# Graph attention: one diagonal addition per row tile in an unrolled GpSimd program, one buffer of raw flips, one of output rows

## The edit

The steps and the slots of the adjacency chunks stay. GpSimd adds the identity only to the chunk of each tile that holds the diagonal, and for the others waits for the load and raises the same semaphore without an operation; for that its program, whose middle rounds were one loop body, is written out with loops of two rounds each. The low part of a flip is made one step earlier (DMA_PARTS 12, was 13), `flip_parts` has two buffers and `flip_raw` and `rows_att` one each (they had one, two and two). SyncE therefore waits for the subtraction of the chunk before ahead of the next four loads, and loads the x1 rows of one tile only when those of the tile before are stored, behind the flip loads of steps 1 and 5. VectorE turns and flips after the mask, and not ahead of it, in the last step of each tile, and the final normalization stands in step 2 of 8, was 3.

```diff
-    PE_AV, DMA_FLIP, DMA_PARTS, DMA_AV = 10, 8, 13, 14
+    PE_AV, DMA_FLIP, DMA_PARTS, DMA_AV = 10, 8, 12, 14
...
-        flip = sb("flip_parts", [P, 2, CH], F32R)
-        flip_raw = sb("flip_raw", [P, 2, CH], F32)
+        flip = sb("flip_parts", [P, 2, 2, CH], F32R)
+        flip_raw = sb("flip_raw", [P, CH], F32)
         q = sb("q", [P, FT, 2, 2 * P], F32R)
-        strip = sb("strip", [P, (2 * NC - 1) * P], BF16)
         mx, sums = sb("mx", [P, 2, NC], F32), sb("sums", [P, 2, NC], F32)
         mrow, nmax = sb("mrow", [P, 2, 1], F32), sb("nmax", [P, 2, 1], F32)
         rsum, rinv = sb("rsum", [P, 2, 1], F32), sb("rinv", [P, 2, 1], F32)
         tick = sb("tick_att", [P, 1], F32)
-        rows = sb("rows_att", [P, 2, D], F32)
...
             def store(n, s):
                 sp.wait_ge(fin_ready, n + 1)
-                sp.dma_start(out[ds(n, 1), :, :].rearrange("o p n -> (o p) n"), rows[:, s, :])\
+                sp.dma_start(out[ds(n, 1), :, :].rearrange("o p n -> (o p) n"), rows[:, :])\
                     .then_inc(out_sent[s], 16)
             def bounce_out(k, j):
...
             def bounce_in(k, j, turnover):
                 i = PPB * k + j
-                if not is_static(k) or i >= 2:
-                    sp.wait_ge(flipped_lo, i - 1)
+                if not is_static(k) or i >= 1:
+                    sp.wait_ge(flipped_lo, i)
                 sp.wait_ge(z_out[j % Z], 16 * (PPB // Z * k + j // Z + 1))
                 for b in range(Q):
                     if turnover and b == Q - 1:
                         sp.wait_ge(out_sent[j // 4], 16 * k)
-                    sp.dma_start(flip_raw[b * B:(b + 1) * B, j % 2, :].rearrange("k (a e) -> k a e", a=Q),
+                    sp.dma_start(flip_raw[b * B:(b + 1) * B, :].rearrange("k (a e) -> k a e", a=Q),
                                  z_dram[j % Z, :, :].rearrange("(a k) (b e) -> b k a e", a=Q, b=Q)[b])\
-                        .then_inc(z_back[j % 2], 16)
+                        .then_inc(z_back, 16)
             def eight(k):
                 for j in range(PPB):
                     i = PPB * k + j
-                    turnover = j in (2, 6) and (not is_static(k) or k >= 1)
+                    turnover = j in (1, 5) and (not is_static(k) or k >= 1)
                     bounce_out(k, j)
                     if not is_static(k) or 1 <= i < PAIRS - PPB + 1:
                         sp.wait_ge(weighted, 2 * i)
                         adj_load(i + PPB - 1, (j - 1) % PPB)
+                    if turnover:
+                        store(2 * k - 2 + j // 4, j // 4)
                     bounce_in(k, j, turnover)
                     if turnover:
-                        x1_load(2 * k + j // 4, j // 4)
-                    if j in (1, 5) and (not is_static(k) or k >= 1):
-                        store(2 * k - 2 + j // 4, j // 4)
+                        x1_load(2 * k - 1 + j // 4, 1 - j // 4)
             eight(0)
             with sp.Fori(1, NT // 2 - 1) as k:
                 eight(k)
             eight(NT // 2 - 1)
             store(NT - 2, 0)
+            sp.wait_ge(out_sent[0], 16 * NT // 2)
+            x1_load(NT - 1, 1)
             store(NT - 1, 1)
             for s in range(2):
                 sp.wait_ge(out_sent[s], 16 * NT // 2)
...
         def _(pool):
             AHEAD = 2
-            def diag(k, s, ahead):
-                p, s = k + (s + ahead) // BODY, (s + ahead) % BODY
+            def ready(k, s, ahead, lowest):
+                p, lowest, s = k + (s + ahead) // BODY, lowest + (s + ahead) // BODY, (s + ahead) % BODY
                 u, c = s // NC, s % NC
+                first = TPB // 2 * c
                 pool.wait_ge(adj_in[s // 2], 16 * (p + 1))
-                col = s * CH + (p % 2) * (2 * P) + u * P
-                off = (NC - 1 - c) * P + (p // 2) * P
-                at = adj[:, :, :].rearrange("p c n -> p (c n)")[:, ds(col, P)]
-                nc.gpsimd.tensor_tensor(at, at, strip[:, ds(off, P)], ALU.add).then_inc(diag_added, 1)
-            def step(k, s):
+                if first <= lowest < first + TPB // 2:
+                    at = adj[:, :, :].rearrange("p c n -> p (c n)")[:, ds(s * CH + (2 * (p - first) + u) * P, P)]
+                    nc.gpsimd.tensor_tensor(at, at, ident[:, :], ALU.add).then_inc(adj_ready, 1)
+                else:
+                    if first <= lowest + TPB // 2 < first + TPB // 2 or (c == 0 and lowest >= 4):
+                        pool.wait_ge(adj_ready, BODY * p + s)
+                    pool.sem_inc(adj_ready, 1)
+            def step(k, s, lowest):
                 if live(k, s, 8):
                     t = BODY * k + s - 8
                     a = (s - 8) % BODY
                     pool.wait_ge(exp_done, t + 1)
                     nc.gpsimd.tensor_tensor(pm[:, slot(a), :], pm[:, slot(a), :], adj[:, a, :], ALU.mult)\
                         .then_inc(weighted, 1)
-                if live(k, s, -AHEAD):
-                    diag(k, s, AHEAD)
                 if not of_pe(s, DMA_PARTS) and live(k, s, DMA_PARTS):
                     i = nth(k, s, DMA_PARTS)
                     b = (s - DMA_PARTS) // 2 % 2
                     pool.wait_ge(flipped_hi, i + 1)
-                    nc.gpsimd.tensor_tensor(by_run(flip[:, LO, :]), raw_runs(b), by_run(flip[:, HI, :]).bitcast(F32),
+                    nc.gpsimd.tensor_tensor(by_run(flip[:, b, LO, :]), raw_runs(),
+                                            by_run(flip[:, b, HI, :]).bitcast(F32),
                                             ALU.subtract).then_inc(flipped_lo, 1)
+                if live(k, s, -AHEAD):
+                    ready(k, s, AHEAD, lowest)
                 if s % NC == 1 and of_tile(k, s, 3):
                     n, r = 2 * k + s // NC - 3, 1 - s // NC
                     pool.wait_ge(veps_ready, n + 1)
                     nc.gpsimd.tensor_tensor(rstd[:, r, :], veps[:, r, :], keep["neg_half"][:, :], ALU.pow)\
                         .then_inc(rstd_ready, 1)
-            nc.gpsimd.memset(strip[:, :], 0.0).then_inc(zeroed, 1)
-            pool.wait_ge(zeroed, 1)
-            mid = strip[:, (NC - 1) * P:NC * P]
-            nc.gpsimd.affine_select(out=mid, in_=mid, compare_op=ALU.not_equal, fill=1.0, base=0,
-                                    pattern=[[-1, P]], channel_multiplier=1).then_inc(strip_ready, 1)
-            pool.wait_ge(strip_ready, 1)
             for s in range(AHEAD):
-                diag(0, s, 0)
-            walk(pool, step)
+                ready(0, s, 0, 0)
+            for k in range(4):
+                for s in range(BODY):
+                    step(k, s, k)
+            for first in range(4, NT // 2 - 2, 2):
+                with pool.Fori(first, first + 2) as k:
+                    for s in range(BODY):
+                        step(k, s, first)
+            for k in range(NT // 2 - 2, NT // 2 + 2):
+                for s in range(BODY):
+                    step(k, s, k)
         @block.scalar
         def _(act):
...
                     nc.scalar.activation(turned[:, HI, :], turnP[:, :], ACT.Copy).then_inc(turned_hi, 1)
                 if not of_pe(s, DMA_PARTS) and live(k, s, DMA_PARTS):
                     i = nth(k, s, DMA_PARTS)
-                    j = (s - DMA_PARTS) // 2 % PPB
-                    uses = (PPB // 2) * k + ((s - DMA_PARTS) // 2) // 2
-                    act.wait_ge(z_back[j % 2], 16 * Q * (uses + 1))
-                    if not is_static(k) or i >= 1:
-                        act.wait_ge(dma_av_done, i)
-                    nc.scalar.activation(by_run(flip[:, HI, :]), raw_runs(j % 2), ACT.Copy).then_inc(flipped_hi, 1)
+                    b = (s - DMA_PARTS) // 2 % 2
+                    act.wait_ge(z_back, 16 * Q * (i + 1))
+                    if not is_static(k) or i >= 2:
+                        act.wait_ge(dma_av_done, i - 1)
+                    nc.scalar.activation(by_run(flip[:, b, HI, :]), raw_runs(), ACT.Copy).then_inc(flipped_hi, 1)
             q_high(0, 0)
             q_high(0, 1)
...
                     nc.vector.transpose(adj[:, a, :].rearrange("p (b g r) -> p g b r", b=Q, g=Q),
                                         pm[:, slot(a), :].rearrange("p (g b r) -> p g b r", b=Q, g=Q))\
                         .then_inc(flipped, 1)
+            def step(k, s):
+                if is_static(k) and k == 0 and s < NC - EARLY:
+                    xt_low(s)
+                if s % NC != NC - 1:
+                    turning(k, s)
                 if s % NC == 0 and of_tile(k, s, 2):
                     n, r = 2 * k + s // NC - 2, s // NC
...
                     dve.wait_ge(x1_in[r], 16 * k)
                     dve.wait_ge(pe_av_done, NC // 2 * (n + 1))
                     dve.wait_ge(dma_av_done, NC // 2 * (n + 1))
-                    nc.vector.scalar_tensor_tensor(out=rows[:, r, :], in0=accP[r][:, 0:D], scalar=rinv[:, r, :],
-                                                   in1=rows[:, r, :], op0=ALU.mult, op1=ALU.add)\
```

(38 more changed lines are left out.)

## What the kernel has to compute

```python
def gc(x, adj, W):
    return jnp.concatenate([x, adj @ x], axis=1) @ W

def L0(x, adj, W1, W2):
    return relu(gc(relu(gc(x, adj, W1)), adj, W2))

def L1(x, S, W, U):
    S = S + eye(4096)
    h = x @ W
    scores = where(S > 0, h @ U @ h.T, -inf)
    att = softmax(scores, axis=-1) * (S > 0)
    return (S * att) @ h

x = layernorm(x + L0(x, adj, W1, W2))
out = layernorm(x + L1(x, adj, W, U))
```

## Baseline

| | before |
|---|---|
| median of 3 runs | 1702.02 us |
| profiled execution, its own time | 1701.33 us |
| its span in the trace | 1699.5 us |
| granted TensorE clock, mean | 0.995 of full speed |
| PE busy | 1647.4 us (97%) |
| VectorE busy | 1091.8 us (64%) |
| ScalarE busy | 755.1 us (44%) |
| GpSimd busy | 654.2 us (38%) |
| masks, L1059, VectorE | x256, 688 ns each |
| weighting, L914, GpSimd | x256, 1342 ns each |
| low part of a flip, L922, GpSimd | x128, 1331 ns each |
| high part of a flip, L984, ScalarE, between 1200 and 1400 us | x32, 629 ns each |
| diagonal additions, L907, GpSimd, between 1200 and 1400 us | x62, 472 ns each |
| PE busy between 1300 and 1400 us | 98.07 us |
| VectorE, ScalarE, GpSimd busy there | 72.79, 42.90, 75.88 us |

### Profiler output for the unedited kernel

The page is one execution under the profiler, slowest core; times in us unless marked ns, Lnnn a source line. Parts: engine busy times, 40 slices in busy tenths (PEclk is TensorE's granted clock), DMA queues, the critical chain, the costliest instruction groups (busy, mean ns, idle before and its releaser), DMA issues. The chain is left out here.

```text
span 1699.5 us, 28711 instructions
## 1 busy us (share of the span) xinstructions
PE 1647.4 (97%) x8272; PEld 1375.7 (81%) x8272; DVE 1091.8 (64%) x2484; ACT 755.1 (44%) x1462; POOL 654.2 (38%) x715
## 2 busy tenths in 40 slices
PE   8999999999999999999889999999999999999996
PEld 6888888888888888888768888888888888888875
DVE  5555445555565666656666777777776777776774
ACT  5555444445543444434424434434444444444443
POOL 0000000000000000000257777777787787787785
PEclk9999999999999999999999999999999999999998
DMA  7655555556555555556555555555555555555542
GB/s 285 216 201 193 185 189 187 178 194 217 192 191 188 203 204 200 188 192 204 179 182 167 166 186 169 170 179 168 174 181 163 179 172 171 181 170 172 180 154 91
DMA packets 173561, 312.80 MB, mean 184 GB/s; under 512 B 19280, under 2 KB 101200, under 8 KB 173520
## 3 DMA queue, kind: packets, MB, share of 16 engines
q1 hardware_dynamic: 166608, 299.70, 53.8%
q10 hardware_dynamic: 6912, 12.59, 2.0%
HBM read 261.88 MB, written 50.33 MB: 184 GB/s over the span
## 5 line engine op out<-in xcount | busy, mean ns | idle before, releaser
L423 DVE TENSOR_TENSOR adj_parts<-adj_raw,adj_parts 128x512 fp32r<-128x512 f32 x512 | 349.9, 691 | 305.1 <-ACT adj_parts L275 304.5
L275 ACT ACTIVATE adj_parts<-adj_raw 128x512 fp32r<-128x512 f32 x512 | 320.9, 631 | 390.0 <-PE aggP L561 380.5
L914 POOL TENSOR_TENSOR pm<-pm,adj 128x512 f32<-128x512 f32 x256 | 343.4, 1342 | 187.3 <-ACT pm L969 187.2
L252 POOL TENSOR_TENSOR rstd<-veps,neg_half 128x1 f32<-128x1 f32 x32 | 18.0, 563 | 803.1 <-DVE veps L506 803.1
L1059 DVE CUSTOM_DVE_ANT_0 pm<-scoreP,bias 128x512 f32<-128x512 f32 x256 | 176.2, 688 | 143.9 <-PE scoreP L1101 142.4
L976 ACT ACTIVATE turned<-turn_att 128x512 fp32r<-128x512 f32 x128 | 76.8, 600 | 344.4 <-PE turn_att L1143 344.4
L969 ACT ACTIVATE pm<-pm,nmax 128x512 f32<-128x512 f32 x256 | 182.6, 714 | 99.4 <-DVE nmax L1068 99.4
L1116 PE MATMUL accP<-node_x,flip_parts 128*128 128x512 f32 x512 | 198.5, 421 | 22.3 <-POOL flip_parts L922 22.2
L559 PE MATMUL aggP<-adj_parts,node_x 128*128 128x512 f32 x512 | 201.6, 394 | 7.8 <-DVE adj_parts L423 7.8
L1099 PE MATMUL scoreP<-node_h,q 128*128 128x512 f32 x512 | 202.6, 396 | 1.2 <-DVE q L994 1.2
L559 PE MATMUL aggP<-adj_parts,node_h 128*128 128x512 f32 x512 | 202.3, 395 | 0.0
(11 more groups left out here) (140 smaller groups left out, 2803.3 us busy)
## 6 DMA issues: line engine op xcount, KB each, us to landing
adj_raw<-adjT SPq DMA_DIRECT2D x256, 512.0 KB, 3.4
adj<-adjN SPq DMA_DIRECT2D x128, 512.0 KB, 3.5
zd<-adj SPq DMA_DIRECT2D x128, 256.0 KB, 2.1
flip_raw<-zd SPq DMA_DIRECT2D x512, 64.0 KB, 2.1
src_raw<-xT SPq DMA_DIRECT2D x8, 512.0 KB, 4.1
h1T<-outT ACTq DMA_DIRECT2D x8, 512.0 KB, 3.6
src_raw<-h1T SPq DMA_DIRECT2D x8, 512.0 KB, 5.2
rows<-x_rows SPq DMA_DIRECT2D x32, 128.0 KB, 3.9
```

The source lines that it names most:

```text
L275: return nc.scalar.activation(out, value, ACT.Copy)
L423: return nc.vector.tensor_tensor(out, value, high.bitcast(F32), ALU.subtract)
L914: nc.gpsimd.tensor_tensor(pm[:, slot(a), :], pm[:, slot(a), :], adj[:, a, :], ALU.mult)\
```

## Forecast, written ahead of the run

The prediction took TensorE to bound the attention stage. Stalls of 61 to 77 us from late x1 loads, less 20 to 25 us of flip waits gained, gave plus 36 to 57 us: 1740 us, range 1688 to 1764.

## Timing with the edit

The kernel now needs 3.2% more time.

The changed kernel took 1755.32 us, the median of 4 runs (1754.47 to 1756.36), against 1701.21 us for the kernel before (1700.07 to 1702.59). The ratio is 1.0318, with a 95% interval from 1.03 to 1.0336: 54 us more.

The account below looks back on a forecast made before the run.

Parts of the forecast that it names:

- TensorE sets the pace: Attention stage: TensorE is busy for about 98% of each 100 us; its smaller and larger flip waits total about 25 us.
- The waits for flipped parts go: TensorE's attention-stage waits for GpSimd's flip subtraction, 21.2 us in 21 waits, should go: minus 20 to 25 us.
- x1 lands 2.2 us after VectorE wants it: Per attention tile, x1 queued behind four flip loads lands at 1301.3, where VectorE read it at 1299.06: 2.2 us stall.
- TensorE stalls for 1.9 to 2.4 us in each of 32 tiles: Turning ends at 1305.5, TensorE wants it at 1303.11: 2.4 us per tile, up to 0.5 less; 61 to 77 us.
- The sum of plus 36 to 57 us: Whole kernel: 61 to 77 us of TensorE stalls over 32 tiles, less the 20 to 25 gained on flip waits.
- The other side: x1 lands before VectorE needs it, slack absorbing the wait; only the gain is left, about 1680 us; faster: chance 0.17.

## Afterwards

### Why the prediction was right, and where a term was off

The main cause of the 54 us is the x1 load that comes too late in nearly every row tile, because two buffers were given up together. With one buffer of output rows the load of a tile's x1 rows can only follow the store of the tile before and stands behind four flip loads in SyncE's queue; with one raw flip buffer those loads, and the four ahead of the store, wait for GpSimd's subtraction of the chunk just before. VectorE then waited for x1 27 times, 84.6 us in all. The low parts of turned chunks that it makes behind this wait came late, TensorE waited 52.1 us for them, and behind most of the longer waits it ran at half its clock for a few us. With the second row buffer put back in the changed kernel the time fell from 1755.3 to 1688.4 us, and with the second raw flip buffer put back, and still one row buffer, to 1687.3 us; one row buffer in the kernel before cost 4.5 us. So neither buffer alone does it, and with either one put back the rest of the change takes 13 to 14 us off the kernel before. The turning behind the last mask makes the late load dearer: with it alone put back ahead of the mask, and both buffers still given up, the kernel took 1723.8 us, 22 above the kernel before.

- **TensorE sets the pace, and each wait of it counts.** Right. Its waits rose by 35.2 us and its busy time by 18.8, together the growth of the span to within 1 us.
- **The waits for flipped parts go, minus 20 to 25 us.** Right in kind, too large in size. That wait fell from 22.3 to 5.3 us over the span. Where x1 was in time, with the second row buffer put back, the kernel took only 13.3 us less than before (1688.4 against 1701.8): TensorE's wait for flipped parts fell by 15.6 us there, but its waits for turned and weighted chunks rose by 6.6 and 1.0, so that 8.0 were left, and its busy time fell by 7.6. GpSimd's new program alone, in the kernel before, gave 7.6 us.
- **x1 lands 2.2 us after VectorE wants it, since its load stands behind flip loads that wait for a subtraction.** Right in mechanism: the load was issued 1.94 us behind the first flip load, as read from before, and the queue waited 148.8 us for subtractions between 1000 and 1600 us and 2.5 us for the store to land. The size was 3.1 us on average. In the tile that was looked at VectorE was ready 1.54 us after the subtraction ended, where the prediction had it about 2 us after; a mask bias ahead of the read took 0.55 us, where it had taken 1.12 in the tile that the prediction used. And VectorE went on 2.7 us after the issue of the load, where 2.2 were taken. What the prediction did not see is that the store is held up in the same way: with two raw flip buffers it goes out 2.4 us after the normalization (median), with one 4.3.
- **TensorE stalls for 1.9 to 2.4 us in each of 32 tiles, less where VectorE has idle time.** This is the step that was mis-sized. The stall was 2.0 to 2.8 us in every second tile only and 0.75 to 1.1 in the others, 1.6 us on average (52.1 us in 33 waits). In the others TensorE still has 1.4 us of matmuls for the next `q` to do, ahead of the turned products. In the tile with 2.24 us two errors cancelled: x1 was 0.9 us later than forecast, but TensorE wanted the turned part 4.7 us after VectorE was ready for x1 (1321.65 to 1326.39), and not 4.05 as in the tile of before (1299.06 to 1303.11), and the way from x1 to the end of the turning took 3.8 us, and not 4.2. The turning moved behind the last mask is part of the stall, as the 1723.8 us without it show.
- **The sum of plus 36 to 57 us.** That the measured 54 us lie in it is in part luck. TensorE's waits alone grew by 35.2 us, below its lower end, since the stalls were shorter than taken, by some 9 to 25 us over the tiles (61 to 77 forecast, 52.1 measured). The rest is a term that the prediction put at nothing: the clock. After the wait of 2.24 us TensorE worked for about 2.8 us at a granted clock of 0.50, and four pairs of products took 2.73 us there (1328.63 to 1331.36), where four of the same kind took 1.40 us (1320.22 to 1321.62) ahead of the wait. In the attention stage 16 waits were followed by a lower clock, and 2 in the kernel before; 14 times 1.33 us is 18.6 us as an estimate, and the busy time of TensorE rose by 18.8 us.
- **The other side, slack that absorbs the late load, about 1680 us.** VectorE had no such slack: its waits for scores hardly moved (142.4 us before, 136.6 after), and in the tile that was looked at they lie in other steps than the read of x1. The 1.4 us of matmuls for `q` were slack of TensorE in every second tile, and they absorbed a part.

What stays open: how the 13 to 14 us divide between GpSimd's relief (7.6 us by itself), the earlier flip and the late turning, what the raw flip buffer alone would cost in the kernel before, and where one row buffer there spends its 4.5 us.

### What to carry to other kernels

Before a second buffer is given up, follow the queue that refills it: not only when its buffer comes free, but what stands ahead of the load in the same queue and what that waits for. Two buffers that are each cheap to give up can be dear together, when one transfer stands behind the other; here either one put back turned plus 54 us into minus 13 or 14. A queue that waits holds up what stands behind it twice, first the store that frees a buffer and then the load that fills it. A stall that is worked out for one tile holds for the tiles that have the same work in them; here every second one had 1.4 us more of it. And look at the length of TensorE's waits as well as at the sum: a tile with one wait of 2.24 us also paid 1.3 us for the slow clock behind it, one with two waits of 0.8 us did not.

### What the runs showed of the hardware

- **Where the clock fell.** In the changed kernel between 1000 and 1600 us, TensorE waited 11 times for 2.02 to 2.79 us. Over the 2 us behind ten of these waits the granted clock was 0.50 to 0.56; behind the longest, of 2.79 us, it was 1.00. It was 1.00 too behind all 11 waits of 0.75 to 1.10 us in this kernel, behind those of up to 1.71 us in the same stretch of the kernel with the x1 load ahead of the flip loads, and behind those of 0.94 to 0.96 us in the kernel before. In the kernel with the early turning two waits of 0.82 and 0.76 us stood 3.8 us apart in one tile, and the clock was 1.00 throughout. So the waits that cost the clock were long ones, but the length alone does not settle it.
- **A small store behind a large load.** The 128 KB store of a tile landed 1.8 us after its issue in the two kernels where it stood behind the flip loads, and 3.5 to 4.2 us after it in the six where it was issued right behind a 512 KB adjacency load (medians between 1000 and 1600 us). No run moved the store alone.
- **A VectorE operation that took three times as long, by its place.** The final normalization of a tile, 128x256 with two scalars, took 1375 ns in the kernel before and 408 ns in the changed one, where it stands a step earlier (8 of each between 1200 and 1400 us):

```profile
L1087 DVE TENSOR_SCALAR rows_att<-rows_att,mv_att,rstd_att 128x256 f32<-128x256 f32 x8 | 11.0, 1375 | 0.0
```

```profile
L1099 DVE TENSOR_SCALAR rows_att<-rows_att,mv_att,rstd_att 128x256 f32<-128x256 f32 x8 | 3.3, 408 | 0.0
```

In the tile of before that was looked at it ran from 1292.04 to 1293.41, while GpSimd subtracted until 1293.27; after, it started at 1312.57, while GpSimd stood idle until 1312.81. It is the place that counts, and not GpSimd's lighter load: in the kernel before with one row buffer, where it stands the step earlier and GpSimd keeps all its additions, it took 465 ns, and with GpSimd's new program and the old place 1379 ns. The Trainium skill, "GPSIMD Engine Reference", section 1 (Specifications), says that GpSimd shares its way to SBUF with VectorE, and names operations of VectorE in a 2-port mode or with two SBUF inputs as those that contend. That it is short where GpSimd is idle at its start and long where GpSimd works fits this sharing; in which mode the normalization runs, and what its place alone is worth in the kernel's time, no run shows.
